# Reading the upper half of fp32 picks as bfloat16, with the weights in three parts, in the expert stage of a graph and expert network

**Trace summary.** How to read it: one execution, slowest core, us unless ns; L and a number is a source line. 1 busy time by engine, 2 the same in 40 slices (tenths; PEclk the granted TensorE clock), 3 DMA queues, 4 the chain that set the end, 5 groups by cost and what they waited for, 6 DMA issues and landing times. The chain is left out here.

```text
span 311.3 us, 4578 instructions
## 1 busy us (share of the span) xinstructions
PE 285.2 (92%) x1690; PEld 191.4 (61%) x1690; DVE 149.2 (48%) x471; ACT 63.5 (20%) x147; POOL 21.9 (7%) x61
## 2 busy tenths in 40 slices
PE   6788776999999999999999989999889999899995
PEld 6454476468546958844364674885777784555952
DVE  5987648830223323305345486544594513405521
ACT  1100245222013212302122000330341040100310
POOL 1500112000000000000000041101100200102000
PEclk9999999999999999999999999999999979999999
DMA  6799800899950693929898360000000023000001
GB/s 216 265 398 325 174 0 2 326 391 383 365 192 0 214 362 117 388 77 376 284 399 320 88 184 0 2 2 1 1 0 2 0 73 98 0 0 0 2 0 67
DMA packets 29634, 47.44 MB, mean 152 GB/s; under 512 B 11982, under 2 KB 12564, under 8 KB 29612
## 3 DMA queue, kind: packets, MB, share of 16 engines
q1 hardware_dynamic: 29612, 47.14, 43.7%
HBM read 46.61 MB, written 0.52 MB: 151 GB/s over the span
## 5 line engine op out<-in xcount | busy, mean ns | idle before, releaser
L764 DVE SCALAR_TENSOR_TENSOR y_lo<-PS,w_slot,y_hi 128x512 fp32r<-128x512 f32 x8 | 6.0, 751 | 43.4 <-ACT y_hi L1114 43.4
L1240 PE MATMUL PS<-ones 128*128 128x128 f32 x166 | 22.0, 289 | 2.1 <-POOL ident L416 2.1
L1240 PEld LDWEIGHTS PS<-ones 128*128 128x128 f32 x166 | 21.2, 205 | 3.1 <-POOL ident L416 2.1
L972 ACT ACTIVATE xnT<-PS 128x512 f32<-128x512 f32 x14 | 8.4, 597 | 68.9 <-PE PS L1185 68.9
L1503 PE MATMUL PS<-ring,hid 128*128 128x512 f32 x48 | 21.2, 595 | 1.2 <-ACT put L1054 1.2
L1377 PEld LDWEIGHTS PS<-gathT,ring 128*128 128x128 f32 x192 | 21.9, 192 | 0.3
L1377 PE MATMUL PS<-gathT,ring 128*128 128x128 f32 x192 | 21.9, 275 | 0.0
L423 POOL TENSOR_SCALAR rstd<-mv 128x1 f32<-128x1 f32 x16 | 3.6, 223 | 254.8 <-DVE mv L489 254.8
L1397 PE MATMUL PS<-hot_dw,hot_sr 128*128 128x512 f32 x64 | 20.9, 436 | 0.2 <-DVE hot_dw L719 0.2
L716 DVE TENSOR_SCALAR hot_sr<-iota,edge_f 128x256 fp32r<-128x256 bf16 x32 | 11.1, 347 | 19.6 <-PE PS L1397 19.6
L1452 PE MATMUL PS<-ring,gathT 128*32 128x512 f32 x160 | 18.2, 595 | 0.3 <-issue 0.3
(11 more groups left out here) (284 smaller groups left out, 472.9 us busy)
## 6 DMA issues: line engine op xcount, KB each, us to landing
ring<-in_L_ffn_we_dram SPq DMA_DIRECT2D x16, 2048.0 KB, 13.1
ring<-in_L_ffn_W_dram SPq DMA_DIRECT2D x2, 1024.0 KB, 12.7
ring<-in_L_ffn_W_dram SPq DMA_DIRECT2D x8, 256.0 KB, 4.5
ring<-in_L_gnn_W_dram SPq DMA_DIRECT2D x1, 2048.0 KB, 8.1
be_now<-in_L_ffn_be_dram SPq DMA_DIRECT2D x20, 64.0 KB, 2.3
ring<-in_L_gnn_W_dram SPq DMA_DIRECT2D x1, 1024.0 KB, 6.3
w1g<-in_L_gnn_weight_dram SPq DMA_DIRECT2D x1, 1024.0 KB, 13.7
ring<-in_L_ffn_We_dram SPq DMA_DIRECT2D x4, 256.0 KB, 3.6
```

The lines of the kernel that those rows point to most:

```text
L1240: mm(PS[:, bank, 0:P], ones[:], ones[:], start=True, stop=True)
```

**Old kernel.**

| | before |
|---|---|
| runs, us | 317.98, 318.6, 314.36 |
| median, us | 317.98 |
| profiled execution, us | 313.01 |
| its span, us | 311.3 |
| PE busy, us (share of the span) | 285.2 (92%) |
| DVE busy, us | 149.2 (48%) |
| ACT busy, us | 63.5 (20%) |
| mean granted clock of TensorE | 0.995 |

**Computes.**

```python
def _L0_ffn_ref(x, gw1, gb1, gw2, gb2, we1, be1, we2, be2):
    ...
    top_w, top_idx = jax.lax.top_k(gate_weights, TOP_K)
    top_w = jax.nn.softmax(top_w, axis=-1)
    combine = jnp.zeros((T, E), dtype=xf.dtype)
    combine = combine.at[jnp.arange(T)[:, None], top_idx].add(top_w)
    out = jnp.zeros_like(xf)
    for e in range(E):
        h = jax.nn.gelu(xf @ we1[e] + be1[e], approximate=False)
        y = h @ we2[e] + be2[e]
        out = out + combine[:, e:e + 1] * y
    return out.reshape(b, s, d)
```

**Patch.** A bfloat16 copy of the identity is made once by ACT. VectorE splits the weights `cw` into three bfloat16 parts, each part what the ones before it leave. `turn_picks` and `weights_of` read the upper 16 bits of each fp32 pick as bfloat16, in place with a step of two; 0 and 1 are exact there. The turn becomes an ordinary product with the identity, and the product with the weights has 24 columns in place of 8. ACT reads the three parts of the unit's expert and sums them in the same instruction (`accum_out`). In the heavy units `turn_picks` and `weights_of` now stand ahead of the edges, and, in the even heavy unit, the wait for half of the activations stands behind them.

```diff
+CW_PARTS = 3
...
+        ident_b = sb("ident_b", [P, P], BF16)
+        cw_parts = sb("cw_parts", [P, NT, CW_PARTS, EXPERTS], BF16)
+        cw_left = sb("cw_left", [P, NT, EXPERTS])
+        w_parts = sb("w_parts", [P, CW_PARTS])
...
             for t in range(NT):
                 weigh(t, True)
+            dve.wait_ge(*at("F0", "cw", NT))
+            done(v.tensor_copy(cw_parts[:, :, 0, :], cw[:]))
+            done(v.tensor_tensor(cw_left[:], cw[:], cw_parts[:, :, 0, :], ALU.subtract))
+            done(v.tensor_copy(cw_parts[:, :, 1, :], cw_left[:]))
+            v.tensor_tensor(cw_parts[:, :, 2, :], cw_left[:], cw_parts[:, :, 1, :], ALU.subtract).then_inc(sig("F0_cw_parts"), 1)
...
+            act.wait_ge(sig("const_ident"), 1)
+            a.activation(ident_b[:], ident[:], ACT.Copy).then_inc(sig("const_ident_b"), 1)
             for t in range(NT):
                 take_transposed("G0", t)
...
                     of = slice(b * rows, (b + 1) * rows)
-                    ins = a.activation(w_slot[of, i % 2:i % 2 + 1], PS[of, YB, N:N + EXPERTS][:, bass.ds(e, 1)], ACT.Copy)
+                    parts = PS[of, YB, N:N + CW_PARTS * EXPERTS].rearrange("p (j e) -> p j e", e=EXPERTS)
+                    ins = a.activation(w_parts[of, :].unsqueeze(2), parts[:, :, bass.ds(e, 1)], ACT.Copy,
+                                       accum_out=w_slot[of, i % 2:i % 2 + 1])
                 ins.then_inc(sig("F0_w_slot"), 1)
...
+            def picks_b(i, t):
+
+                words = pickT[:, t, (i + 1) % 2, :].bitcast(BF16)
+                return words.rearrange("p (n h) -> p n h", h=2)[:, :, 1]
+
             def turn_picks(i):
 
                 pe.wait_ge(sig("F0_pickT"), i + 1)
                 for t in range(NT):
-                    ins = turn(PS[:, YB, t * P:(t + 1) * P], pickT[:, t, (i + 1) % 2, :].bitcast(F32), ident[:])
+                    ins = mm(PS[:, YB, t * P:(t + 1) * P], picks_b(i, t), ident_b[:], start=True, stop=True)
                 return ins
 
             def weights_of(i):
 
-                pe.wait_ge(*at("F0", "cw", NT))
+                pe.wait_ge(sig("F0_cw_parts"), 1)
                 for t in range(NT):
-                    ins = mm(PS[:, YB, N:N + EXPERTS], pickT[:, t, (i + 1) % 2, :].bitcast(F32), cw[:, t, :],
-                             start=t == 0, stop=t == NT - 1)
+                    ins = mm(PS[:, YB, N:N + CW_PARTS * EXPERTS], picks_b(i, t),
+                             cw_parts[:, t].rearrange("p j e -> p (j e)"), start=t == 0, stop=t == NT - 1)
                 ins.then_inc(sig("F0_turned"), 1)
...
                     scatter(i - 1)
+                    turn_picks(i + 1)
+                    weights_of(i + 1)
+                    edges(EDGES_TO[i], front)
                     if i % 2 == 0:
                         pe.wait_ge(sig("F0_act"), HEAVY.index(i) * HC + HC // 2)
-                    edges(EDGES_TO[i], front)
-                    turn_picks(i + 1)
-                    weights_of(i + 1)
...
             gather(0)
+            pe.wait_ge(sig("const_ident_b"), 1)
             turn_picks(0)
```

**Estimate beforehand.** TensorE's issue-to-issue time was taken to bound the expert stage: 317.98 - 2.3 (shorter pair) - 1.0 (order) + 0.8 (VectorE's split) = 315.5 us, 8 times in 10 between 312.0 and 318.6 us.

**Effect.** Run time went down by 1.5%.

The changed kernel took 309.67 us (median of four runs, 308.75 to 313.83) beside 316.52 us (median of four, 314.36 to 318.6) for the kernel before. The ratio is 0.985, with a 95% interval of 0.9801 to 0.9898: 1.5% faster, about 4.7 us. (This ratio and those of the experiments leave disturbed runs out, so they are not the quotients of the medians.) Of some 315 us the interval is 3.2 to 6.3 us; 2.5 us were forecast.

What follows compares the result with a forecast made beforehand.

Steps and rivals of the forecast that it cites:

- the base: Time of the kernel before from which the forecast subtracted its gains: 317.98 us.
- The engine that counts: Expert stage: TensorE is never let go, so its time from issue to issue and its few waits count.
- The pair's term: Turn of the picks and product with the weights, in bfloat16: 0.58 to 0.25 us, seven units, 2.3 us gained.
- The order's term: Odd heavy units: ACT's copy runs under TensorE's edge products; 1.0 us gained of 1.2 us waited by second-layer products.
- VectorE's term: Four small operations behind the weights delay first edges and first biased rows; all 0.8 us lie on the path.
- The accumulating copy on ACT: ACT's copy in the expert stage: no row to size it; the edges were expected to cover it.
- The strongest way to the other side: ACT's accumulating copies make TensorE wait in every unit, eating both gains; VectorE's 0.8 us remains: 318.8 us.

**Why the prediction fell short of the measured gain.**

**What missed.** 315.5 us were forecast and 309.67 us measured, 5.8 us less. The largest part is the base from which the gain was taken: 317.98 us, where 19 other runs of the kernel before had a median of 314.57 us, 3.4 us less. Two terms of the gain were too small, the pair's and the order's, by 1.1 us together. The remaining 1.3 us no run explains for certain; two of the four runs of the changed kernel had TensorE's full clock throughout, five of those 19 had it.

**What made the kernel faster.** The expert stage, where the change acts, went from 136.65 to 133.09 us, 3.56 us less. The main cause is the bfloat16 pair: on its own, in the old order and with VectorE's split paid, it took 1.93 us off the stage. The new order alone took off 1.39 us. The two together leave 0.24 us of the 3.56 us, most of which is that the old order would also have had to wait for ACT's longer copy (0.67 us in place of 0.58 us, twice).

**The engine that counts was right.** The forecast took TensorE as almost never waiting in the stage and counted its time from issue to issue. The gains in it went through to the span: TensorE's busy time in the stage fell by 130.14 - 126.61 = 3.53 us and the stage by 3.56 us.

**The pair's term was mis-sized: 0.33 us per unit were forecast, 0.42 us measured.** The forecast took the turn and the product with the weights, both in bfloat16, at 0.25 us together (its own pieces, twice 0.08 us and twice 0.04 us, add up to 0.24 us); they hold TensorE for 0.18 us (0.58 us before in unit 4, up to 0.64 us in other units). It had bounded them between packed bfloat16 tiles, 0.02 to 0.03 us apart, and the fp32 turn, 0.11 us, and was too careful about the strided halves. They load like packed tiles: 98 ns for the picks read with a step of two, 96 to 99 ns for packed bfloat16 tiles, and 187 to 192 ns in the fp32 product. The page "TensorE: Matmul & The Clock Gate" of the Trainium skill, section "Weight-path perf modes — Fast Weight Load (FWL) and DoubleRow", says that a load of 128 columns in a type other than fp32 is a fast one, strided too. The trace agrees with that: 98 ns with the step, about half of the fp32 load. With 1.93 us for the stage, 0.82 us for the split and 0.18 us for the longer waits, the seven pairs gave 2.9 us where 2.3 us were forecast. Most of it is the product with the weights: with it back in fp32, the split dropped, and the turn left in bfloat16, the stage was 1.74 us longer than with the whole change.

**The order's term was mis-sized: 1.0 us forecast, 1.39 us measured alone and 3.56 - 1.93 = 1.63 us on top of the new pair.** The forecast let ACT's copy of the turned picks run under the edge products, and counted only 1.0 us of the 1.2 us that the second-layer products waited for it. All of it went (0.0 us on the page after). And the short products no longer stand right ahead of a wait: in the old order the fp32 pair ran 0.73 us to the beginning of the wait, in the middle of work it holds TensorE for 0.58 us. Ahead of the new pair the order also hides the longer waits that the accumulating copy would have caused.

**VectorE's term was right: 0.8 us forecast, 0.82 us measured.** The split of the weights into three parts was put on the path in full. Without the split the first hidden rows were turned 14.38 us into the stage, with it 15.20 us. The accumulating copy on ACT, of which the forecast had no row, adds an instruction of 0.20 us, and as the forecast expected the edges cover it: the second-layer products wait for nothing.

**The base was too high.** The forecast took 2.5 us from 317.98 us, the median of three runs. That is above every one of the 19 other runs of the kernel before (312.04 to 317.65 us, median 314.57 us), and the profiled execution, 313.01 us, was known. The range, made around the first number, began at 312.0 us; the changed kernel took 309.67 us. The kernel before scatters with TensorE's granted clock: its five executions at a clock of 1.00 took 312.04 to 312.71 us, the other 14, at 0.978 to 0.995, took 313.3 to 317.65 us. The two of the changed kernel at 1.00 took 308.75 and 309.22 us, those at 0.982 and 0.978 took 310.12 and 313.83 us. At the full clock the distance is thus about 3.2 us (312.2 to 309.0), near the 3.56 us of the stage. The measured 4.7 us has an interval of 3.2 to 6.3 us, so it does not contradict this. That the clock took the rest more often from the kernel before would fit, but it is not shown. Whether the change has a part in the clock is open too, since four runs of the changed kernel are too few to tell. The strongest way to the other side, a TensorE that waits for ACT in every unit, did not occur.

**What to carry to other kernels.**

Put short products whose result another engine must copy ahead of independent long ones, so that the copy runs under them. Before a small gain is forecast, sort the runs of the kernel before by granted clock, forecast the difference between executions at the same clock, and give the level a range of its own: three runs were too few to find a level that moved from 312.04 to 317.65 us with the clock.

**What the runs showed of the hardware that was not expected.**

- A bfloat16 stationary load read with a step of two took 98 ns, a packed one 96 to 99 ns. From start to start a bfloat16 product with 128 columns took about 0.06 us and one with 24 columns about 0.03 us.
- The accumulating copy on ACT appears as two instructions: 0.17 us for the copy of three numbers per partition and 0.20 us for a separate read of the accumulator.
- TensorE's clock fell after the same wait of 0.74 us in some executions and not in others: the 16 transposes behind it took 3.36 us before and 1.97 us after the change, 1.97 us in two of the variants and 3.13 and 3.62 us in the other two.
- A fall of the clock early in the expert stage cost nothing where VectorE was the slower engine: with the pair in bfloat16 in the old order the first hidden rows were turned 15.21 us into the stage, in the changed kernel at the full clock 15.20 us. With one part of the weights in place of three VectorE came to the picks 0.63 us sooner and then had to wait for TensorE.
